# DLRM tower on one core: interaction dots accumulated in PSUM as two products, another split of picked and gathered tables, another order of transposes and layer steps

### Which function is being tuned?

```python
e = stack([tbl_f[ids[:, f]] for f in range(26)], axis=1)      # ids 2048 x 26, tables 1000 to 125000 rows x 128
combined = concatenate([dense[:, None, :], e], axis=1)        # 2048 x 27 x 128
inter = einsum('bfd,bgd->bfg', combined, combined)[:, iu0, iu1]   # 351 pairs of each sample
h = concatenate([dense, inter, dense], axis=1)                # 2048 x 607
h = maximum(h @ W1 + b1, 0)                                   # 512
h = maximum(h @ W2 + b2, 0)                                   # 256
y = h @ W3                                                    # 1
```

### What does the change do?

Nine tables are picked (sets of 2, 2, 2, 2 and 1) and 17 gathered, so a tile has five turns, the last of one table, and a duo ten. The high parts are scaled by one half and the low parts become x - 2 * (x/2 rounded), so that half of the whole dot is one sum of two products in one PSUM region: each group of four samples takes two matmuls of 112 columns instead of one of 224. ScalarE copies one half of the partitions out and VectorE the other, each once per unit. The picks have four PSUM banks instead of two, taken in turn by successive sets, and both parts of a chunk follow each other. After the first duo the one-hots are built by a tensor-tensor operation against integer row numbers. Rings grow (6 to 8 one-hots, 3 to 4 id buffers), rows are a ring of 20 single tables, the sums of pairs stand after the first tile of dots of the next duo, and turns and layer steps have new places.

```diff
-PICK_SETS = [(2, 5), (6, 10), (13, 14), (20, 22), (23, 24)]
+PICK_SETS = [(2, 5), (6, 10), (13, 14), (20, 22), (23,)]
...
-BATCHES = GATHERS // TB
+BATCHES = -(-GATHERS // TB)
...
-ROW_BUFS = 5
-RING = 6
-ID_BUFS = 3
+ROWS = 20
+RING = 8
+ID_BUFS = 4
...
+EARLY = 2
+LATE = TURNS - EARLY - SETS
+
+def turns_after_set(u, k):
+    return [u * TURNS + r for r in (range(EARLY + 1) if u == 0 and k == 0 else [EARLY + k])]
+
+def turns_after_unit(u, i, n):
+    places = (1, 3, 5) if u < DUOS - 1 else (1, 5, 7)
+    if i == 0:
+        return [u * TURNS + EARLY + SETS + r for r in range(LATE) if places[r] == n]
+    return [(u + 1) * TURNS + r for r in range(EARLY) if (1, 5)[r] == n and u + 1 < DUOS]
+
+def steps_after_unit(u, i, n):
+    if u == 0:
+        return []
+    if u < DUOS - 1:
+        return [m for m in range(L3_STEP) if i == 1 and (0, 2, 3, 4, 6, 7)[m] == n]
+    if i == 0:
+        return [m for m in range(L2_STEP) if (2, 3, 4, 6)[m] == n]
+    return list(range(L2_STEP, STEPS)) if n == UNITS - 1 else []
+
+def step_after_set(u, k):
+    return u >= 2 and k == 0
...
-        dot_ps = [ps(f"dot_ps{k}", [P, 2, 4 * P]) for k in range(2)]
-        pick_ps = ps("pick_ps", [P, 2, 2 * COLS])
+        dot_ps = [ps(f"dot_ps{k}", [P, UNIT, P]) for k in range(2)]
+        pick_ps = ps("pick_ps", [P, 2, 2, 2 * COLS])
...
+            def pick_set(s):
+                k = s % SETS
+                if s >= 2:
+                    pe.wait_ge(pick_out, 2 * (s - 1))
+                for c in range(PICK_CHUNKS):
+                    n = s * PICK_CHUNKS + c
+                    pe.wait_ge(onehot_ready, n + 1)
+                    for t in range(len(PICK_SETS[k])):
+                        for part in range(2):
+                            mm = pe.matmul(pick_ps[:, s % 2, part, t * COLS:(t + 1) * COLS], parts[:, FIRST_OF_SET[k] + t, part, c, :],
+                                           onehot[:, n % RING, t * COLS:(t + 1) * COLS],
+                                           start=(c == 0 and t == 0), stop=(c == PICK_CHUNKS - 1 and t == len(PICK_SETS[k]) - 1))
+                    mm.then_inc(pick_done, 1)
...
                 for m in range(UNIT):
                     low = t % 2 * P + (n * UNIT + m) * LANES
-                    mm = pe.matmul(dot_ps[d % 2][:, m // 2, m % 2 * 2 * WIDE:(m % 2 + 1) * 2 * WIDE].rearrange("p (w l x) -> p w l x", w=2, l=LANES),
-                                   xl[:, 0, low:low + LANES, :].rearrange("d l x -> d (l x)"), xl[:, :, low:low + LANES, 0:SLOT],
-                                   start=True, stop=True)
+                    to = dot_ps[d % 2][:, m, 0:WIDE].rearrange("p (l x) -> p l x", l=LANES)
+                    for part in range(2):
+                        mm = pe.matmul(to, xl[:, 0, low:low + LANES, :].rearrange("d l x -> d (l x)"), xl[:, part, low:low + LANES, 0:SLOT],
+                                       start=(part == 0), stop=(part == 1))
...
-                    nc.vector.tensor_scalar(onehot[:, n % RING, :], ids_bc[0:PICK_K, s % ID_BUFS, :], row_of[0:PICK_K, c:c + 1], None,
-                                            ALU.is_equal).then_inc(onehot_ready, 1)
+                    if u == 0:
+                        nc.vector.tensor_scalar(to, src, row_of[0:PICK_K, c:c + 1], None, ALU.is_equal).then_inc(onehot_ready, 1)
+                    else:
+                        nc.vector.tensor_tensor(to, src, row_int[0:PICK_K, c:c + 1].to_broadcast([PICK_K, wide]), ALU.is_equal
+                                                ).then_inc(onehot_ready, 1)
...
-                nc.vector.tensor_tensor(to, src, turn_views(n, 0)[0].bitcast(F32), ALU.subtract).then_inc(misc_free[turn_job(n) % 2], 1)
+                nc.vector.scalar_tensor_tensor(to, turn_views(n, 0)[0].bitcast(F32), -2.0, src, ALU.mult, ALU.add
+                                               ).then_inc(misc_free[TURN_JOB[n] % 2], 1)
...
-                for j in range(2):
-                    to = dot_views(t, n, j, 1)[0]
-                    last = nc.vector.tensor_tensor(to, dot_views(t, n, j, 1)[1], to, ALU.add)
-                last.then_inc(dot_out, 1)
+            def dots_out(t, n):
+                dve.wait_ge(dot_done, t * UNITS + n + 1)
+                nc.vector.tensor_scalar(*dot_views(t, n, 1), 2.0, None, ALU.mult).then_inc(dot_out[1], 1)
...
-                for j in range(2):
-                    last = nc.scalar.mul(*dot_views(t, n, j, 0), 0.5)
-                last.then_inc(dot_high, 1)
+            def dots_out(t, n):
+                act.wait_ge(dot_done, t * UNITS + n + 1)
+                nc.scalar.mul(*dot_views(t, n, 0), 2.0).then_inc(dot_out[0], 1)
...
+                        if u >= 1 and (i, x) == ((1, 0) if ahead else (0, 2)):
+                            sum_pairs(u - 1)
```

More of the change, by code:

```diff
@@ L25 @@
 PICKS = len(PICKED)
+FIRST_OF_SET = [sum(len(s) for s in PICK_SETS[:k]) for k in range(SETS)]
 PICK_ROWS = 1000
 PICK_CHUNKS = 8
-HALF_CHUNKS = PICK_CHUNKS // 2
 PICK_K = PICK_ROWS // PICK_CHUNKS
 EVEN_K = PICK_K // 16 * 16
-SET_CHUNKS = SETS * PICK_CHUNKS
 GATHERED = [f for f in range(TABLES) if f not in PICKED]
@@ L40 @@
 TURN_SLOT = 4
-SET_SLOT = [2] + [TURN_SLOT + GATHERS + 2 * k for k in range(SETS - 1)]
-ORDER = [0] + [f + 1 for f in PICK_SETS[0]] + [f + 1 for f in GATHERED] + [f + 1 for s in PICK_SETS[1:] for f in s]
+SET_SLOT = [2] + [SLOT - sum(len(s) for s in PICK_SETS[1:k + 1]) for k in range(1, SETS)]
+SLOT_TABLE = {SET_SLOT[k] + n: f for k, s in enumerate(PICK_SETS) for n, f in enumerate(s)}
+SLOT_TABLE.update({TURN_SLOT + g: f for g, f in enumerate(GATHERED)})
+ORDER = [0] + [SLOT_TABLE[x] + 1 for x in range(DENSE_SLOT + 1, SLOT)]
 TILES = BATCH // P
@@ L75 @@
 L3_STEP = L2_STEP + H2 // P
[L77 to L95, removed]
@@ L98, in among_dots, with batch_slots @@
[L98 to L102, removed]
+assert PK == KB * FEATS + REST and SHIFTS == KB * PCHUNKS + 1 and SLOT_TABLE.keys() == set(range(2, SLOT))
+EARLY = 2
+LATE = TURNS - EARLY - SETS
+def batch_slots(b):
+    return range(b * TB, min(b * TB + TB, GATHERS))
+def turns_after_set(u, k):
+    return [u * TURNS + r for r in (range(EARLY + 1) if u == 0 and k == 0 else [EARLY + k])]
@@ new lines, in after_ring, with misc_jobs, turn, step @@
+def after_ring(k):
+    return range(min(RING + k * PICK_CHUNKS, SETS * PICK_CHUNKS), min(RING + (k + 1) * PICK_CHUNKS, SETS * PICK_CHUNKS))
+def step_after_set(u, k):
+    return u >= 2 and k == 0
+def misc_jobs():
+    turn_job, layer_job = {}, {}
+    def turn(n):
+        turn_job[n] = len(turn_job) + len(layer_job)
+    def step(u, m):
+        layer_job[u, m] = len(turn_job) + len(layer_job)
+    for u in range(DUOS):
+        for k in range(SETS):
+            if step_after_set(u, k):
+                step(u - 2, L3_STEP)
+            for n in turns_after_set(u, k):
+                turn(n)
+        for i in range(2):
+            for x in range(UNITS):
+                for n in turns_after_unit(u, i, x):
+                    turn(n)
+                for m in steps_after_unit(u, i, x):
+                    step(u - 1, m)
+    for m in range(STEPS):
+        step(DUOS - 1, m)
+    assert sorted(turn_job) == list(range(TURNS * DUOS)) and len(layer_job) == DUOS * STEPS
+    return turn_job, layer_job
@@ L105, in build @@
+TURN_JOB, LAYER_JOB = misc_jobs()
 def build(nc, dense, ids, ids_t, tables, W1d, W1p, b1, W2, b2, W3, out):
@@ L118, in build @@
         ids_bc = sb("ids_bc", [P, ID_BUFS, 2 * COLS], I32)
-        rows = sb("rows", [P, ROW_BUFS, TB, DIM])
+        rows = sb("rows", [P, ROWS, DIM])
         xl = sb("xl", [P, 2, COLS, APART], F32R)
@@ L157, in build @@
         dense_in = [sem(f"dense_in{k}") for k in range(2)]
-        rows_in = [sem(f"rows_in{i}") for i in range(ROW_BUFS)]
+        rows_in = [sem(f"rows_in{n}") for n in range(TURNS)]
         table_in = [sem(f"table_in{n}") for n in range(PICKS)]
@@ L191, in turn_views, with pick_views @@
         def turn_views(n, part):
[L192 to L196, removed]
+            t, low, wide = n // BATCHES % 2 * P, TURN_SLOT + n % BATCHES * TB, len(batch_slots(n % BATCHES))
+            return xl[:, part, t:t + P, low:low + wide], misc_ps[TURN_JOB[n] % 2][:, 0:wide * P].rearrange("d (f s) -> d s f", f=wide)
+        def pick_views(s, part):
+            k, wide = s % SETS, len(PICK_SETS[s % SETS])
+            return (xl[:, part, :, SET_SLOT[k]:SET_SLOT[k] + wide],
+                    pick_ps[:, s % 2, part, 0:wide * COLS].rearrange("d (f s) -> d s f", f=wide))
         def dense_views(u, i, part):
@@ L200, in dense_views, with dot_views @@
             return xl[:, part, i * P:(i + 1) * P, DENSE_SLOT].rearrange("d (g l) -> d g l", l=LANES), src
-        def dot_views(t, n, j, part):
+        def dot_views(t, n, j):
             q = (t % 2) * GROUPS + n * UNIT
             low, high = HALF * j, HALF * j + PAIR_H
-            src = dot_ps[(t * UNITS + n) % 2][low:high, :, 0:4 * WIDE].rearrange("p b (g w x) -> p w x b g", g=2, w=2)
```

(165 more changed lines are left out.)

91 lines of the change are left out of this document (35 added, 56 removed).

### Where does the old version spend its time?

How to read it: one execution, slowest core, us unless ns; L and a number is a source line. 1 busy time by engine, 2 the same in 40 slices (tenths; PEclk the granted TensorE clock), 3 DMA queues, 4 the chain that set the end, 5 groups by cost and what they waited for, 6 DMA issues and landing times.

```text
span 443.8 us, 7060 instructions
## 1 busy us (share of the span) xinstructions
PE 375.8 (85%) x2464; PEld 338.4 (76%) x2464; DVE 307.9 (69%) x696; ACT 213.8 (48%) x483; POOL 261.8 (59%) x263
## 2 busy tenths in 40 slices
PE   0547878999999999989999999999989998998048
PEld 0547866998988888888898889889878888887035
DVE  4378777686887777678787778778877786776010
ACT  1244464336753566436733664357535754376002
POOL 5777577277757774677747774777477747400000
PEclk9968785799999999999999999999999999999559
DMA  6998721464446682655266745644466826500520
GB/s 175 207 239 199 200 74 53 112 139 96 119 97 142 118 114 72 139 143 103 86 134 143 85 116 129 138 96 117 99 139 116 117 67 139 125 2 0 112 54 2
DMA packets 51610, 50.54 MB, mean 114 GB/s; under 512 B 32216, under 2 KB 44128, under 8 KB 51575
## 3 DMA queue, kind: packets, MB, share of 16 engines
q1 hardware_dynamic: 40340, 31.86, 37.6%
q0 software_dynamic: 8192, 16.79, 13.4%
q10 hardware_dynamic: 3042, 1.44, 1.6%
HBM read 41.08 MB, written 8.97 MB: 113 GB/s over the span
## 4 chain that ended last, share of the span: by engine, by line
PE 58%; DMA 14%; DVE 11%; ACT 7%; SPq 6%; issue 2%; ACTq 1%
PE pick_ps L385 24%; PE dot_ps L399 11%; PE misc_ps L418 10%; DMA ids_bc<-in_ids_t 7%; PE misc_ps L424 6%; DMA dots<-in_tbl 5%; SPq L245 4%; DVE dots L490 4%; PE misc_ps L416 4%; PE misc_ps L370 3%; DVE onehot L469 2%; ACT dots L576 2%; DMA scratch<-dots 2%; DVE hidden L496 2%; ACT xl L571 2%
## 5 line engine op out<-in xcount | busy, mean ns | idle before, releaser
L351 POOL DMA_INDIRECT rows<-in_tbl,idx x256 | 260.9, 1019 | 120.9 <-issue 74.3
L385 PE MATMUL pick_ps<-onehot,parts 125*128 125x256 f32 x1280 | 184.6, 301 | 33.0 <-DVE onehot L469 17.2
L385 PEld LDWEIGHTS pick_ps<-onehot,parts 125*128 125x128 f32 x1280 | 169.4, 199 | 42.9 <-issue 19.1
L469 DVE TENSOR_SCALAR onehot<-ids_bc,row_of 125x512 fp32r<-125x512 int32 x320 | 141.4, 494 | 30.7 <-DMA ids_bc<-in_ids_t 23.4
L490 DVE TENSOR_TENSOR dots<-dot_ps,dots 60x224 f32<-60x224 f32 x256 | 99.2, 388 | 33.2 <-ACT dots L576 29.8
L399 PE MATMUL dot_ps<-xl 128*128 128x224 f32 x512 | 94.1, 316 | 10.9 <-DVE dots L490 5.3
L576 ACT ACTIVATE dots<-dot_ps 60x224 f32<-60x224 f32 x256 | 89.9, 351 | 18.9 <-PE dot_ps L399 15.8
L399 PEld LDWEIGHTS dot_ps<-xl 128*128 128x128 f32 x512 | 74.1, 203 | 24.6 <-DVE dots L490 15.8
L569 ACT CAST xl<-pick_ps 128x512 fp32r<-128x512 f32 x40 | 25.3, 633 | 106.5 <-PE pick_ps L385 106.5
L476 DVE TENSOR_TENSOR xl<-misc_ps,xl 128x512 fp32r<-128x512 f32 x64 | 44.2, 690 | 30.8 <-ACT xl L559 29.5
L584 ACT ACTIVATE hidden<-misc_ps,bias 128x256 f32<-128x256 f32 x48 | 22.8, 474 | 64.9 <-PE misc_ps L418 51.6
(11 more groups left out here) (21 smaller groups left out, 55.3 us busy)
## 6 DMA issues: line engine op xcount, KB each, us to landing
ids_bc<-in_ids_t SPq DMA_DIRECT2D x40, 256.0 KB, 8.2
scratch<-dots SPq DMA_DIRECT2D x30, 189.0 KB
hidden<-scratch SPq DMA_DIRECT2D x180, 27.0 KB
rows<-in_tbl,idx POOLq DMA_INDIRECT x256
dots<-in_tbl SPq DMA_DIRECT2D x8, 448.0 KB
scratch<-dots SPq DMA_DIRECT2D x60, 42.2 KB
dense_t<-in_dense SPq DMA_DIRECT2D x8, 128.0 KB, 2.9
hidden<-in_tbl SPq DMA_DIRECT2D x2, 448.0 KB
```

Of the source, the lines that this page charges most:

```text
L351: pool.indirect_dma_start(out=rows[:, n % ROW_BUFS, slot, :], out_offset=None, in_=tables[GATHERED[g]][:, :], in_offset=bass.IndirectOffse ...
L385: mm = pe.matmul(pick_ps[:, part, t * COLS:(t + 1) * COLS], parts[:, 2 * k + t, part, c, :], onehot[:, n % RING, t * COLS:(t + 1) * COLS], ...
L469: nc.vector.tensor_scalar(onehot[:, n % RING, :], ids_bc[0:PICK_K, s % ID_BUFS, :], row_of[0:PICK_K, c:c + 1], None, ALU.is_equal).then_in ...
```

### How fast was the old version?

| | |
|---|---|
| time, median of 3 | 447.23 us |
| profiled execution | 445.61 us, span 443.8 us |
| mean granted TensorE clock | 0.935 of full speed |
| TensorE matmuls, busy | 375.8 us (85%), 2464 |
| TensorE weight loads, busy | 338.4 us (76%), 2464 |
| VectorE | 307.9 us (69%) |
| ScalarE | 213.8 us (48%) |
| GpSimd | 261.8 us (59%) |
| chain that ended last | TensorE 58%, DMA 14%, VectorE 11%, ScalarE 7% |

### What happened to the run time?

Change in run time: +8.5%.

The changed kernel takes 487.28 us (median of 4 runs, 483.23 to 492.6) beside 448.12 us: a ratio of 1.0846, 95% interval 1.0747 to 1.0945. The profiled execution, 492.6 us with a span of 490.8, is the slowest of the four; they differ mainly by TensorE's mean granted clock (0.889 in the profiled one, 0.901 to 0.911 in the others).

The account below looks back on a forecast made before the run. TensorE was taken to bound the steady part, through the spacing of its instructions. From 447 us, +13 over seven duos and -8 at the start and end gave 452 us, range 430 to 465.

Parts of the forecast that it names:

- +2 us per duo: Per duo: dots +8.4 us, transposes +0.2, picks -2.1, waits let go 4 to 5; +13 us over seven duos.
- 7 us off at the start: First dots: full TensorE work may keep the clock up, -3 us; one table fewer and half a set, -4 us.
- 1 off at the end: Last duo: second-layer steps move into the wait for the scratch, -1 us.
- a floor of 0.132 us per product: Picks and dots: weight load sets a spacing of 0.132 us, which a dot product of 112 columns costs too.
- The rival: Dots: spacing follows columns below some width, say 0.110 us at 112; 2.8 us back a duo, near 432 us; no own chance.
- The slack: Dots hold about 17 us of work in 22.5, picks 23 in 24.4; some 6 us slack, 4 to 5 let go.
- The clock: First dots, clock at 0.60 before: full TensorE work may keep it up, -3 us; steady stretches taken at full clock.
- May stay hidden: VectorE's one-hots, now built by a tensor-tensor operation, may stay hidden; no time was added for them.

Follow-up runs that it names:

- The kernel with pairs in time: Changed kernel with layer steps, pair sums, store and pair loading at the places of the kernel before: 468.46 us, ratio 1.0386.

### Why was the prediction wrong?

The forecast was a loss of about 1%, 452 us within 430 to 465, made of two more microseconds per duo and gains at the start; the loss was 8.5%. The direction was right, but with a chance of 0.40 for slower and 0.37 for faster that was hardly a call. Two mechanisms were wrong: how much waiting the change would save, and that the clock would stay up.

**Main cause.** Two costs of similar size. Twice as many dot products cost TensorE, which bounds the kernel, 4 to 5 us per duo: the new dots alone in the kernel before made 472.17 us of 450.55. And the new places of the layer steps, pair sums, store and pair loading let TensorE's granted clock fall to half in every duo from the second on: with these alone put back, the changed kernel took 468.46 us instead of 487.28, and its clock from 90 to 420 us was 1.00 instead of 0.93. The profiled spans can be cut at the first dot product of the second and of the last duo:

| us | until the second duo's dots | six duos | per duo | from the last duo's dots on |
|---|---|---|---|---|
| before | 105.2 | 282.1 | 47.0 | 56.5 |
| new dots alone | 100.4 | 307.9 | 51.3 | 60.6 |
| changed, places put back | 103.4 | 302.4 | 50.4 | 61.1 |
| changed | 103.3 | 321.6 | 53.6 | 65.9 |

The prediction had +2 us per duo, 7 us off at the start and 1 off at the end. Of the 6.6 us that a duo of the changed kernel grew, 3.2 come from the places, and 3.4 remain without them.

**The spacing of narrow products.** The prediction took a floor of 0.132 us per product from rows of weight loads (four in 0.53 us), and expected a product of 112 columns to cost it too. The mechanism was right, the size was not: a row of loads ends with its last load, which takes 0.19 us. These lines show a row of loads for the dots before and one changed (start us, us), then the mean time of one load in ns, before (155 to 347 us) and changed (170 to 260 us):

```profile
220.96 0.52 PEld L399 LDWEIGHTS dot_ps<-xl 128*128 128x128 f32 x4 [0.30 <-DVE dots L490]
161.42 2.75 PEld L439 LDWEIGHTS dot_ps<-xl 128*128 128x128 f32 x24 [0.22 <-issue]
...
L399 PEld LDWEIGHTS dot_ps<-xl 128*128 128x128 f32 x267 | 36.4, 191 | 9.7 <-DVE dots L490 5.2 <-issue 3.0
L439 PEld LDWEIGHTS dot_ps<-xl 128*128 128x128 f32 x192 | 23.6, 192 | 2.6 <-issue 2.1
```

So products of 224 columns follow each other every (0.52 - 0.19) / 3 = 0.11 us, and those of 112 columns every (2.75 - 0.19) / 23 = 0.111 us. Half the columns saved nothing. The 64 more products of a duo cost 64 x 0.111 = 7.1 us, not 8.4; this error was in the change's favour. The rival, that the spacing follows the columns below some width, named 0.110 us, and 112 columns do take that, but so do 224, so there was nothing for it to give back. The Trainium skill, page "TensorE: Matmul & The Clock Gate", section "Back-to-back issue gap", says that the spacing comes from weight load and matmul together and gives about 81 ns at 128 columns; the first part fits a spacing that is the same for 112 and 224 columns, the figure does not fit these float32r products, and the 0.11 us measured decide.

**The slack: the first step that failed.** The prediction counted 17 us of work in the 22.5 us of dots before, and let 4 to 5 us of waits per duo go. But each layer product of float32 is two instructions in the trace: a first-layer step calls four and shows 8, a second-layer step the same, the last layer 4. The prediction does not show how its 17 was added. By its own spacings, 64 products of 0.132, 12 transposes of 0.118 and the layer products of 0.21 make 15.3 us with one instruction each and 20.8 us with two. So there were less than 2 us to give in that stretch, not 5.5. What went in the end: 7.1 us of dots and 0.2 of transposes were added and 1.9 of picks (16 of about 0.12) were saved, 5.4 in all. With the places put back a duo grew by 3.4, so 2.0 us of waits went, half of what the prediction had let go.

**The clock: not in the sum at all, the second step that failed.** The prediction asked whether full work would keep the clock up in the first dots, and took 1.00 for granted elsewhere, as the trace before showed it. In the changed kernel the clock fell behind the first tile of the second to the seventh duo: 9.36 of 9.50 us busy by the profile, narrow products and three turns, then a wait of 0.81 us for the pair sums, then 1.2 GHz for 3 to 18 us. It is not the narrow products: alone they left the clock at 1.00, and the rest of the change with the old wide products had 0.91 from 90 to 420 us and took 472.39 us, though with waits of its own.

**What of the places it is stays open.** In these six duos the clock fell during or just behind a wait of TensorE among the dots. Neither part is enough by itself. A tile without layer steps kept 1.00 in the first dots of the kernel with the new dots alone, where 72 narrow products stood in a row and TensorE waited no longer than 0.18 us behind the first product. A wait kept it too: 1.44 us, with layer steps around it, in the kernel with the places put back. Both together do it often, not always: with the old one-hots the same wait of 0.81 to 0.87 us was followed by half clock in four duos of six. Layer steps spread over both tiles with the pair sums still late made TensorE wait 1.72 us in the first tile, and took 502.66 us; sums four units earlier turned the wait into one of 1.06 us for a copy, and half clock stayed in five duos of six. The kernel with pairs in time waited for them 0.4 us in all from 90 to 430 us, instead of 6.5, and had no half clock there. That fits a wait behind a stretch without layer steps, but early sums with all steps still in the second tile and no wait anywhere were not tried in the steady part.

**The start and the end.** The prediction gave the first dots 3 us back if TensorE's full work kept the clock up. With the new dots alone it did: the clock was 1.00 there, and the second duo's dots came 4.8 us earlier than before. In the changed kernel the first dots run at 0.54, where the kernel before had 0.60. Seven turns instead of five stand among the first picks, and the eighth, after two units of dots, waits 1.90 us for gathered rows. That wait is not needed for the fall: with the places put back it is absent, and the clock fell to 0.50 all the same. What it is stays open. With one table fewer the first dots began at 48.91 instead of 58.03 us, but at half clock they lasted until 80 us, as before, so of 7 us forecast 1.9 came. At the end the prediction had 1 us less for second-layer steps that move into the scratch's wait; TensorE's wait there fell from 18.5 to 13.2 us, but the last duo's dots took 30.2 us instead of 22.2, with waits of 1.67 and 1.00 us and a clock of 0.83.

**One-hots.** "May stay hidden" was half right: the tensor-tensor form takes 0.69 us where the tensor-scalar form takes 0.49, and the fourth set of picks stretches from 4.08 to 4.72 us. With the old form the changed kernel took 476.95 us, about 10 us less. This overlaps with the other two costs, and the three do not add up.

### What carries over to other kernels?

Splitting one product into two narrower ones to let PSUM do an addition pays only where the engine that did the addition is on the path; here TensorE was, and a product with half the columns cost as much as a whole one. Before reading a spacing from a row of instructions, take off the time of the last one. Before counting slack in a stretch, count instructions in the trace rather than calls in the source. And when work is moved out of a stretch on TensorE, look at the granted clock of that stretch afterwards: a busy share near 100% and a full clock before the change do not promise a full clock after it.

### What did the runs show of the hardware that was not expected?

In a row of products in float32r with 128 stationary columns, one with 112 moving columns takes 0.11 us and one with 224 the same: half the columns save nothing. And the clock fell to 1.2 GHz after a stretch that the profile shows as 99% busy, followed by a wait of less than a microsecond; the kernel before had waits of up to 0.7 us at the same kind of place, with layer steps among its dots, and kept 2.4 GHz. The same wait behind the same stretch was not always followed by the fall.
